# Recurrence of a time-mix layer: k·v written into the state buffer, the broadcast bank released after the product, fill units in another order

**Trace summary.** One profiled execution on the slowest core, in us unless ns is written; L12 is line 12 of the kernel. 1 busy time (PEld: TensorE's weight loads), 2 busy tenths in 40 slices (PEclk: granted clock), 3 DMA queues, 4 the chain that ended last, 5 costly groups with the idle time before them and its releaser, 6 DMA issues. The chain is left out here.

```text
span 4011.8 us, 71126 instructions
## 1 busy us (share of the span) xinstructions
PE 3660.3 (91%) x21676; PEld 2802.5 (70%) x21676; DVE 2950.0 (74%) x6738; ACT 2034.6 (51%) x5166; POOL 1832.1 (46%) x1256
## 2 busy tenths in 40 slices
PE   7999999899999988999999878999999999999976
PEld 6777777777777767999999655555555656565543
DVE  6777777888888876555665457787877888787783
ACT  5777777777777775545555322333332333333321
POOL 5444444644444440000000036676766767676661
PEclk9999999999999999999999988999999999999988
DMA  5344434544444442001000300000000000000000
GB/s 151 94 105 114 108 96 100 145 123 122 126 110 115 117 121 98 32 31 47 31 31 31 121 14 19 25 25 25 25 25 25 25 25 25 25 25 25 19 19 16
DMA packets 143809, 256.54 MB, mean 64 GB/s; under 512 B 24384, under 2 KB 29248, under 8 KB 142624
## 3 DMA queue, kind: packets, MB, share of 16 engines
q1 hardware_dynamic: 143648, 254.48, 23.3%
HBM read 107.61 MB, written 33.55 MB: 35 GB/s over the span
## 5 line engine op out<-in xcount | busy, mean ns | idle before, releaser
L463 POOL TENSOR_TENSOR a_prob<-a_prob,a_rsums 128x512 f32<-128x512 f32 x512 | 542.4, 1061 | 780.2 <-DVE a_rsums L645 780.0
L1443 POOL TENSOR_TENSOR c_S<-c_S,c_rT 128x1024 f32<-128x1024 f32 x256 | 604.6, 2362 | 311.3 <-DVE c_S L1798 311.3
L535 ACT ACTIVATE a_prob<-a_t,a_tmin 128x256 f32<-128x256 f32 x1024 | 512.7, 501 | 364.3 <-DVE a_tmin L638 363.3
L1798 DVE TENSOR_TENSOR_SCAN c_S<-c_wT,c_vb 128x512 f32<-128x512 f32 x512 | 625.2, 1221 | 50.5 <-issue 8.4
L1793 DVE TENSOR_TENSOR c_vb<-c_kT,c_vb 128x510 f32<-128x510 f32 x512 | 351.4, 686 | 282.2 <-PE c_vb L2007 256.8
L634 DVE SCALAR_TENSOR_TENSOR a_ps_s<-a_ps_s,a_mask 128x512 f32<-128x512 f32 x512 | 357.4, 698 | 172.6 <-PE a_ps_s L741 103.4
L638 DVE CUSTOM_DVE_ANT_0 a_t<-a_ps_s,a_mneg 128x256 f32<-128x256 f32 x1024 | 394.2, 422 | 60.1 <-issue 0.7
L751 PE MATMUL a_ps_t<-w_ident,a_prob 128*128 128x128 f32 x2048 | 323.4, 281 | 27.9 <-ACT a_probT L545 18.6
L2007 PE MATMUL c_vb<-c_vhl,c_spread 128*128 128x512 f32 x512 | 275.0, 563 | 63.5 <-DVE c_S L1798 50.3
L741 PE MATMUL a_ps_s<-a_stack 96*128 96x256 f32 x1024 | 230.7, 308 | 84.4 <-DMA a_stack<-a_parts_qk 65.1
L545 ACT COPY a_probT<-a_ps_t 128x512 f32<-128x512 f32 x512 | 288.5, 564 | 1.6 <-PE a_ps_t L751 1.6
(11 more groups left out here) (255 smaller groups left out, 10027.9 us busy)
## 6 DMA issues: line engine op xcount, KB each, us to landing
a_stack<-a_parts_qk SPq DMA_DIRECT2D x768, 128.0 KB, 2.4
x<-w_x_out SPq DMA_DIRECT2D x48, 512.0 KB, 2.8
w_x_in<-x SPq DMA_DIRECT2D x48, 512.0 KB, 3.9
w_x_out<-x SPq DMA_DIRECT2D x32, 512.0 KB, 3.5
w_x_in<-in_x SPq DMA_DIRECT2D x16, 512.0 KB, 3.6
w_x_out<-in_x SPq DMA_DIRECT2D x16, 512.0 KB, 3.6
a_enc<-in_ctx SPq DMA_DIRECT2D x16, 512.0 KB, 4.4
b_xb<-x SPq DMA_DIRECT2D x16, 512.0 KB, 4.4
```

The costliest lines, as they stand in the source:

```text
L463: nc.gpsimd.tensor_tensor(prob[:, h % 4, :, :], prob[:, h % 4, :, :], rsums[:, h, :].unsqueeze(2).to_broadcast([P, TC, T]), ALU.mult).then ...
L535: op = nc.scalar.activation(prob[:, n % 4, tc, :], t[:, n % 2, tc, :], ACT.Exp, bias=tmin[:, n, tc:tc + 1], scale=-1.0, accum_out=psums[:, ...
L1443: nc.gpsimd.tensor_tensor(S[:, n % 4, :, :], S[:, n % 4, :, :], rT[:, par, :, :], ALU.mult).then_inc(z_ready, 1)
L1798: nc.vector.tensor_tensor_scan(flat(pair(S[:, n % 4, :, :], i)), flat(pair(wT[:, par, :, :], i)), flat(x), 0.0, ALU.mult, ALU.add).then_in ...
```

**Timings so far.**

| | before |
|---|---|
| time, median of 3 runs | 4004.84 us |
| profiled execution, its own time | 4013.57 us |
| its span in the trace | 4011.8 us |
| mean granted TensorE clock | 0.958 |
| busy: TensorE, VectorE, ScalarE, GpSimd | 3660.3, 2950.0, 2034.6, 1832.1 us |
| instructions of the scan (L1798) | 512, mean 1221 ns |
| instructions of the product (L1793) | 512, mean 686 ns |
| products by r on GpSimd (L1443) | 256, mean 2362 ns |

**Task.**

```python
def step(s, inp):
    k_l, v_l, w_l, r_l = inp
    a = k_l[..., :, None] * v_l[..., None, :]
    out = jnp.einsum('bhs,bhst->bht', r_l, faaaa * a + s)
    s_new = a + w_l[..., None] * s
    return (s_new, out)
seq = tuple((z.transpose(1, 0, 2, 3) for z in (k, v, w, r)))
_, outs = jax.lax.scan(step, s0, seq)
```

**Patch.** The product of k and v is no longer written back into the PSUM tile `vb` but into the SBUF buffer `S[n % 4]`, where the scan then reads it and writes its states over it. TensorE's next broadcast into a half of `vb` waits for the product of the step before (`multiplied`) instead of its scan. The copy of the start state comes ahead of the wait for the broadcast, and the wait for `summed` ahead of that copy. The units of `FILLS` and `FILLS_0` and some steps in `AT`, `ADD_XA` and `LN1_AT_0` stand in another order.

```diff
-    FILLS = {0: (["mw0", "mk0"], ["mw1", "mk1"]), 1: (["g0"], ["y0", "y1"]), 2: (["g1", "dec1"], []), 3: (["k0"], ["k1", "mr0", "mv0"]), 4: ([], ["zT0", "zT1"]), 5: (["mr1", "mv1"], ["o0"]), 6: (["o1"], ["r0"]), 7: ([], ["r1", "mg0", "dec20"]), 8: ([], ["bonus0", "bonus1", "xcT0", "xcT1"]), 9: (["mg1", "dec21"], ["v0"]), 10: ([], ["v1"]), 11: (["kk0"], ["rr0", "kk1"]), 12: ([], ["rr1"]), 13: (["xaT0", "xaT1"], []), 14: (["kv0"], ["kv1"]), 15: ([], ["t"])}
...
-    AT = {"y": 1, "variance": 2, "root": 2, "norm": 2, "gate": 3, "ln2_root": 6, "ln2_norm": 8, "sxc": 8, "scale_k": 9, "scale_r": 10, "add_k": 9, "add_r": 9, "out": 15, "ln1_stats": 11, "ln1_root": 10, "ln1_norm": 12, "sx": 12, "scale_x": 14, "add_x": 13, "rk": 6}
-    ADD_XA = (0, 0, 5, 5, 9)
+    FILLS = {0: (["mw0", "mk0"], ["mw1", "mk1"]), 1: (["g0"], ["y0", "y1"]), 2: (["g1", "dec1"], []), 3: (["k0"], ["k1"]), 4: (["zT0", "zT1", "mr0", "mv0"], ["mr1", "mv1"]), 5: ([], ["o0"]), 6: (["o1"], ["r0", "r1"]), 7: (["mg0", "dec20"], []), 8: (["bonus0"], ["bonus1", "xcT0", "xcT1"]), 9: (["mg1", "dec21"], ["v0"]), 10: ([], ["v1"]), 11: (["kk0"], []), 12: (["kk1"], ["rr0"]), 13: (["xaT0", "xaT1"], ["rr1"]), 14: (["kv0"], ["kv1"]), 15: ([], ["t"])}
...
+    AT = {"y": 1, "variance": 2, "root": 2, "norm": 2, "gate": 3, "ln2_root": 6, "ln2_norm": 7, "sxc": 8, "scale_k": 10, "scale_r": 11, "add_k": 9, "add_r": 10, "out": 15, "ln1_stats": 11, "ln1_root": 11, "ln1_norm": 11, "sx": 12, "scale_x": 14, "add_x": 13, "rk": 6}
+    ADD_XA = (0, 1, 3, 4, 10)
...
+    LN1_AT_0 = {"ln1_stats": 11, "ln1_root": 11, "ln1_norm": 12}
...
-                    x = pair(vb, i)
-                    dve.wait_ge(vb_filled, half(k, n, i))
-                    nc.vector.tensor_tensor(x[:, :, 1:T], pair(kT[:, par, :, :], i)[:, :, 0:T - 1], x[:, :, 1:T], ALU.mult)
-                    nc.vector.tensor_copy(x[:, :, 0], s0[:, par, 2 * i:2 * i + 2, n])
-                    nc.vector.drain()
+
+                    x = pair(S[:, n % 4, :, :], i)
                     if i == 0 and (not first(k) or n >= 4):
                         dve.wait_ge(summed, k * (RS // 2) + ((n - 4) // 2 + 1))
+                    nc.vector.tensor_copy(x[:, :, 0], s0[:, par, 2 * i:2 * i + 2, n])
+                    dve.wait_ge(vb_filled, half(k, n, i))
+                    nc.vector.tensor_tensor(x[:, :, 1:T], pair(kT[:, par, :, :], i)[:, :, 0:T - 1], pair(vb, i)[:, :, 1:T],
+                                            ALU.mult).then_inc(multiplied, 1)
+                    nc.vector.drain()
                     nc.vector.tensor_tensor_scan(flat(pair(S[:, n % 4, :, :], i)), flat(pair(wT[:, par, :, :], i)), flat(x),
                                                  0.0, ALU.mult, ALU.add).then_inc(scanned, 1)
...
-                        pe.wait_ge(scanned, half(k, n - 1, i))
+                        pe.wait_ge(multiplied, half(k, n - 1, i))
```

More of the change, by code:

```diff
@@ L1104, in phase_c @@
-    FILLS_0 = {0: ([], ["Xt"]), 1: (["g0"], ["mw0", "mk0"]), 2: (["mw1", "mk1"], ["g1"]), 3: ([], ["dec1", "k0"]), 4: ([], ["k1"]), 5: ([], ["mr0", "mv0"]), 6: (["mr1", "mv1"], []), 7: ([], ["r0"]), 8: ([], ["r1"]), 9: (["y0", "y1"], ["v0"]), 10: (["bonus0"], ["bonus1", "mg0", "dec20"]), 11: (["v1"], ["mg1", "dec21"]), 12: (["zT1", "o0", "o1"], ["xcT0", "xcT1", "kk0", "rr0", "kk1", "rr1"]), 13: (["xaT0", "xaT1"], []), 14: (["kv0"], ["kv1"]), 15: ([], ["t"])}
-    AT = {"y": 1, "variance": 2, "root": 2, "norm": 2, "gate": 3, "ln2_root": 6, "ln2_norm": 8, "sxc": 8, "scale_k": 9, "scale_r": 10, "add_k": 9, "add_r": 9, "out": 15, "ln1_stats": 11, "ln1_root": 10, "ln1_norm": 12, "sx": 12, "scale_x": 14, "add_x": 13, "rk": 6}
@@ L1107, in phase_c @@
-    ADD_XA = (0, 0, 5, 5, 9)
+    FILLS = {0: (["mw0", "mk0"], ["mw1", "mk1"]), 1: (["g0"], ["y0", "y1"]), 2: (["g1", "dec1"], []), 3: (["k0"], ["k1"]), 4: (["zT0", "zT1", "mr0", "mv0"], ["mr1", "mv1"]), 5: ([], ["o0"]), 6: (["o1"], ["r0", "r1"]), 7: (["mg0", "dec20"], []), 8: (["bonus0"], ["bonus1", "xcT0", "xcT1"]), 9: (["mg1", "dec21"], ["v0"]), 10: ([], ["v1"]), 11: (["kk0"], []), 12: (["kk1"], ["rr0"]), 13: (["xaT0", "xaT1"], ["rr1"]), 14: (["kv0"], ["kv1"]), 15: ([], ["t"])}
+    FILLS_0 = {0: ([], ["Xt"]), 1: (["g0"], ["mw0", "mk0"]), 2: (["mw1", "mk1"], ["g1"]), 3: ([], ["dec1", "k0"]), 4: ([], ["k1"]), 5: ([], ["mr0", "mv0"]), 6: (["mr1", "mv1"], []), 7: ([], ["r0"]), 8: ([], ["r1"]), 9: (["y0", "y1"], ["v0"]), 10: (["bonus0"], ["bonus1", "mg0", "dec20"]), 11: (["v1"], ["mg1", "dec21"]), 12: (["zT1", "o0", "o1"], ["xcT0", "xcT1", "kk0", "kk1", "rr0"]), 13: (["xaT0", "xaT1"], ["rr1"]), 14: (["kv0"], ["kv1"]), 15: ([], ["t"])}
@@ L1126, in phase_c @@
     units, units_0 = table(FILLS), table(FILLS_0)
-    TAIL = ["xaT0", "xaT1", "kv0", "kv1", "t"]
+    TAIL = ["xaT0", "xaT1", "rr1", "kv0", "kv1", "t"]
     for u in (units, units_0):
@@ L1218, in phase_c @@
         th_ready, g_used = sem("th_ready"), sem("g_used")
-        w_ready, vb_filled, scanned = sem("w_ready"), sem("vb_filled"), sem("scanned")
+        w_ready, vb_filled, multiplied, scanned = sem("w_ready"), sem("vb_filled"), sem("multiplied"), sem("scanned")
         z_ready, summed, acc_read = sem("z_ready"), sem("summed"), sem("acc_read")
@@ L1254, in step_of @@
         def step_of(k, name):
-            return LN1_AT[name] if name in LN1_AT and isinstance(k, int) and k == -1 else AT[name]
+            if name in LN1_AT and before(k, 1):
+                return (LN1_AT if before(k, 0) else LN1_AT_0)[name]
+            return AT[name]
         def after_front(k):
```

**Outcome.** Run time went up by 10.2%.

The changed kernel takes 4416.38 us (median of 4 runs, 4415.51 to 4417.74) against 4004.61 us beside it: a ratio of 1.1023, 95% interval 1.1007 to 1.1039, so 412 us slower. The profiled execution's span is 4413.7 us, with a mean granted TensorE clock of 0.915.

The account below looks back on a forecast made before the run. The prediction took TensorE as the recurrence's bound before. Scans and GpSimd sharing one resource, with handovers, would add about 210 us, less little from the release, giving 4205 us, range 4040 to 4320.

Parts of the forecast that it names:

- TensorE bounded the recurrence before: Recurrent block, kernel before: TensorE is the bound, busy 188.35 of 200 us, against VectorE 161.85 and GpSimd 140.75.
- a scan with both inputs in SBUF excludes GpSimd: Recurrence: scan and GpSimd share one exclusive resource, read from a subtraction taking 937 ns beside busy GpSimd, 693 beside idle.
- the sum of scan and GpSimd times: Recurrence: 312.6 us of scans plus 563 us of GpSimd per 800 us, at least 152 us more over 1600.
- an allowance for handovers: Recurrence: handovers between scans and GpSimd included, about 210 us more; no separate size given.
- the copy was taken as free: Recurrence: the prediction counted only scans and GpSimd operations as sharing; it gave the start-state copy no term.
- what order and release give: Recurrence: release and order save about 40 us, 3965 us if the scan does not exclude GpSimd; faster had chance 0.17.
- The early release: Broadcast bank: takes the 1.22 us scan out of TensorE's wait before the broadcast matmul, about 31 us over 1600.

**Why the prediction failed on the size.**

The prediction was slower, at 4205 us with a range of 4040 to 4320; the kernel took 4416.38 us, 412 us more than before instead of 200. The direction held, and so did half of the mechanism: the scan and GpSimd exclude each other. But the copy of the start state, which pays in the same way, was missing from the sum.

*Right: TensorE bounded the recurrence before.* It was busy 188.35 of 200 us. A kernel changed in the same way, but with one PSUM input for the scan (the broadcast bank in place of the decay, which is thus left out) and one for the operation that writes the start state, and with the bank released by the scan, is called the kernel with neither below. In it TensorE is busy 193.26 of 200 us, and it takes 3983.3 us.

*Right: a scan with both inputs in SBUF excludes GpSimd.* The prediction read this from a subtraction of two SBUF tiles that took 937 ns beside a busy GpSimd and 693 ns beside an idle one. In the changed kernel the scan's mean rose from 1221 to 1787 ns; with an input from PSUM in place of the decay it fell back to 1224. With the scan alone left with all inputs in SBUF, and the start state written by an operation with a PSUM input, the kernel took 4244.01 us, 261 us more than with neither. The prediction had about 210 for this, from the sum of scan and GpSimd times and an allowance for handovers; that term was 51 us too small. That it came so near is partly luck. At the lengths of before, a half takes 1.22 us of scan and 2.2 us of GpSimd, so the 221 halves that this kernel does in 800 us fill only about 755 of them (an estimate), and the sum was not what held it up.

*Wrong: the copy was taken as free.* This is the step that failed. The prediction summed scans and GpSimd's operations alone and put the copy at nothing, without a reason. But the change also turned the destination of the 128x2 start-state copy from PSUM to SBUF, and this copy from SBUF to SBUF waits for GpSimd too: 879 ns in the mean, 156 before, for two elements a partition. One that began inside a GpSimd product took 1.95 us and ended 0.02 us after it; beside an idle GpSimd it takes 0.14 us. It stands right behind a scan, where GpSimd has often just started a 2.36 us product, and it holds up the product of k and v behind it. With the copy alone left so, and the scan given a PSUM input, the kernel took 4113.04 us, 130 us more than with neither; scan and copy together bring 433, 42 more than one by one, and why that is more stays open. So of the 211 us by which the prediction fell short, the copy has 130, its meeting with the scan's wait 42, and the scan's own term 51; the new order gave back a little more than allowed. The copy's two-element width said nothing of its cost: the wait is as long as the rest of GpSimd's instruction.

The trace of the kernel before had the price of it, in a row that the prediction did not read, a one-input operation on 128x2 elements from SBUF to SBUF in the same block:

```profile
L1677 DVE TENSOR_SCALAR c_ln_ve<-c_ln_mv 128x2 f32<-128x2 f32 x31 | 14.2, 457 | 2.7 <-issue 0.4
```

The 16 of these that ran beside an idle GpSimd took 0.17 us each. The 15 that began inside a GpSimd product took 0.69 to 0.84 us and ended within 0.03 us of it. So the 457 ns in the mean was mostly waiting. The Trainium skill, page "SBUF — State Buffer", section "Who interferes with whom", names copies and tensor-scalar operations in the two-port mode, and operations with two SBUF inputs beside a GpSimd instruction that reads SBUF, as those that contend with GpSimd: the first to issue keeps the shared ports for its whole instruction, the other blocks until then. The 879 ns copy, the 1787 ns scan and the 675 ns product with one SBUF input agree; that the copy runs in the two-port mode is not shown apart from its wait.

*Wrong in kind: the cost was reckoned as a shared resource's sum.* By that sum the loss is at least 152 us. But scans and GpSimd's work, at their lengths of before, fill only about 690 of 800 us in the changed kernel, which does 202 halves in that time (an estimate of the same kind). What set the time was VectorE, whose instructions stand one behind the other in the timeline, so that each wait holds up what follows. Its work grew by 1.28 us in each of 512 halves, 654 us; by the estimate from one stretch it could take about 209 of them from its idle time, and it reached 190.51 us busy in 200.

*Half right: what order and release give.* The prediction allowed about 40 us for both. The new order with the recurrence of before took 3986.42 us, about 25 less than the kernel before (ratio 0.9942, interval 0.9925 to 0.9958), mostly by waits of TensorE for GpSimd that fell from 16.9 to 3.2 us in 800. The early release gave nothing that can be seen here: TensorE's wait before the broadcast rose from 15.3 to 47.2 us in 800, because VectorE had become the slower engine. What the release is worth without those waits was not measured.

So the main cause of the measured 412 us is that moving the product from PSUM to SBUF left two VectorE instructions, scan and copy, with only SBUF operands beside a GpSimd that worked 140.75 of 200 us before: with a PSUM input for both, everything else but the early release as changed, the loss is gone (3983.3 us). The early release was not tried alone. It does not explain the lengths: it does not touch the operands of scan or copy, and VectorE waited for the broadcast only 1.3 us in 800 in the changed kernel.

**What to carry to other kernels.**

When a tile moves from PSUM to SBUF, list every VectorE instruction that thereby has two SBUF inputs, or copies from SBUF to SBUF, small ones too, and look how busy GpSimd is there; here each waited up to the rest of a GpSimd instruction, and the scan held GpSimd up in turn. One PSUM operand was enough to avoid it: the scan fell back to 1224 ns with one, and the operation in place of the copy took 152 ns. For the scan this was an experiment and no remedy, since it left the decay out. Before pricing, look for a row of the same form (inputs, destination, beside a busy GpSimd) anywhere in the trace, and compare its mean with an instance beside an idle one.

**What was not expected of the hardware.**

A copy of two elements a partition lasted 1.95 us, until the GpSimd product under way had ended. And a scan that reads and overwrites an SBUF tile took 1224 ns beside a GpSimd busy 141.83 of 200 us, when its other input lay in PSUM.
